# Layer norm, linear attention and a gated FFN on one core: weight blocks rounded later, tiles 1 to 5 normalised on DVE, two roots in one power, the last chunk in two DVE steps

## The chip, the cores and the metric

The kernel runs on one core of a Trainium2 chip. The metric is the device time of one execution in microseconds (us). The engines are TensorE (PE), VectorE (DVE), ScalarE (ACT), GpSimd (POOL) and SyncE (SP, which only issues DMAs here). They run side by side, each in the order of its own program, and wait for one another by semaphores. Tensors lie in SBUF, products come out in PSUM. PSUM is written out by hand as two banks of `ring_a`, four of `ring_b`, one bank `turn` for transposes and one `sums` for small column sums.

## What is computed

```python
x = L0_attn_X                                # [2, 1024, 512] float32
xn = layernorm(x)
Q, K, V = split(xn @ W_in.T + b_in)          # 512 each
Q, K = rope(Q), rope(K)                      # first 256 features
A = sum over tokens of (K / |K|) * V
s = (A * Q) @ W_out.T + b_out + xn
fp8 = lambda w: w.astype(float8_e4m3fn)
gate = silu((xn @ fp8(gate_w)) * gate_scale) # inner width 1536
up = (xn @ fp8(up_w)) * up_scale
g = silu(((gate * up) @ fp8(down_w)) * down_scale)
out = x + s * g
```

## The kernel before

The 2048 tokens are 16 tiles of 128 (`NT`), eight to a batch, and 4 chunks of 512 (`NCH`). Nearly every product is made of 16-bit parts: an operand is split in a high half and a low half, and two or three products are added up.

**The head** loads tile 0 and the K weights, makes the squares of the four K weight blocks, sums them over partitions with PE, derives a scale and splits the weights: ACT the high halves (`weight_high`), DVE the low halves (`weight_low`).

**The K stage** is a loop over the 16 tiles. Step t on PE: the K product of tile t (`k_tile`, 12 products of 512 columns), the transposes of tile t + 2 into `turn` (`transposes`, both halves), and the Gram products of tile t − 3 (`gram`, 12 products into the four `ring_b` banks, which add up over a batch). On DVE, step t takes K out of PSUM (`take_k`), makes the statistics of tile t + 4, the low half of normalised tile t + 3 (`xn_low`), rounds weight blocks (`quantise`), and makes the low half and the running sum of K tile t − 1 (`k_low`, `add_k`). On ACT it is the high half and the full normalisation of tile t + 3 (`xn_high`, `normalise`), the sum of squares of K tile t (`square_k`), the emptying of `turn` for tile t + 2 (`evacuate_turned`), the high half of K tile t − 1 (`k_high`), and the first half of work on weight blocks (`scale_up`). POOL rotates K tile t − 1 (`rotate_k`, four operations), then raises the variance of tile t + 4 (`rsqrt_var`) and the sum of squares of K tile t (`norm_k`) to the power −1/2. `rotate_k(t)` waits until `add_k` is done with tile t − 1. At step 10 DVE multiplies the four banks of batch 0 with V's weights (`take_gram`), and PE's Gram products of tile 8 wait for each bank.

**Weight blocks.** FFN weights come in nine pieces of four blocks (36 blocks). For each ACT makes squares (of gate and up only) and a scaled copy, and DVE rounds it in two operations. How many blocks come in which step stands in the tables `UP` (ACT) and `ROUND` (DVE). Six scaled copies fit. A raw buffer is loaded anew when its piece is rounded (three buffers, in the order of `PIECES`).

**After the K stage** PE makes the four Q products of chunk 0 between the last Gram products, then for each chunk: 12 blocks of a gate and an up product (8 products of 512 columns each), the next chunk's Q, the down product and the output product. In the first chunk `gate_up(0)` also carries rounding, the scale of A (`scale_a`) and the FFN scales 1 and 2 (`ffn_scale`). For these PE sums columns over partitions (`sum_partitions`), after block 1 for A, after 2 for scale 1 (`f1`), after 6 for scale 2 (`f2`). PE's sum waits for DVE's `add_squares` of that name and for DVE to have taken the sum before. In chunk 0 the low half of the fused block is made by POOL.

**The end.** `take_out` makes `out = (product * inv + xb) * gg + xf`, in three DVE operations for the last chunk; for earlier chunks POOL does the third (`finish`). `xb` is normalised x plus the output bias.

Of the kernel before, what the change touches and what calls it, by code (L numbers as in the profile page):

```python
# [7 lines left out]
P = 128  # L8
B, S, D, I = 2, 1024, 512, 1536
KC = D // P  # L10
# [37 lines left out]
NX = 8  # L48
# [7 lines left out]
ROUND_END = [4]  # L56
ROUND = ROUND_K + ROUND_POST + ROUND_GU + ROUND_Q + ROUND_END
UP_K = [0] + [1] * 8 + [0] * 6 + [1]
UP_POST = [2, 2, 1, 1]
UP_GU = [2, 2, 1, 1, 2, 1, 1, 1, 0, 1, 0, 1]  # L60
# [29 lines left out]
def build(nc, x, w_qk_t, w_v, b_qc, b_k, b_vc, w_out_t, b_out, gate_w, up_w, down_w, gate_s, up_s, down_s,  # L90
          cos_f, sin_f, cos_t, sin_t, out):
    with ExitStack() as ctx:
# [30 lines left out]
        veps = sb("veps", [P, NT])  # L123
        rstd = sb("rstd", [P, NT])
# [32 lines left out]
        ksq = sb("ksq", [P, NT])  # L157
        krn = sb("krn", [P, NT])
# [7 lines left out]
        mhalf = sb("mhalf", [P, 1])  # L166
# [44 lines left out]
        xn_ready = sem("xn_ready")  # L211
# [40 lines left out]
        xb_ready = sem("xb_ready")  # L252
        y_ready = sem("y_ready")
# [22 lines left out]

        def wait_xn_low(eng, t):

            eng.wait_ge(xn_lo_ready, t + 1)

        def squares_place(key):

            kind, n = key
            if kind in "gu":
                return (wg if kind == "g" else wu)[:, :, n * D:(n + 1) * D]
            return split_of(kind)[0]

# [40 lines left out]
        def _(sp):  # L328
# [21 lines left out]
            def store(t):  # L350
                sp.wait_ge(out_ready, t + 1)
# [23 lines left out]
            for t in range(10, 13):  # L375
                load_x(t)
            load_piece(("g", 1))
            for t in range(13, NT):
                load_x(t)
# [12 lines left out]
            for n in range(3):  # L392
                sp.wait_ge(out_stored[n], 16 * len(range(n, NT, 3)))

        @block.gpsimd
        def _(pool):
# [16 lines left out]
            def rsqrt_var(t):  # L413
                pool.wait_ge(stats_ready, t + 1)
                n = done(pool.tensor_scalar(veps[:, t:t + 1], mv[:, t, 1:2], LN_EPS, 1.0, ALU.add, ALU.mult))
                pool.wait_ge(pool_done, n)
                pool.tensor_tensor(rstd[:, t:t + 1], veps[:, t:t + 1], mhalf[:, 0:1], ALU.pow).then_inc(rstd_ready, 1)
# [4 lines left out]
            def norm_k(t):  # L422
                pool.wait_ge(ksq_ready, t + 1)
                n = done(pool.tensor_tensor(krn[:, t:t + 1], ksq[:, t:t + 1], mhalf[:, 0:1], ALU.pow))
                pool.wait_ge(pool_done, n)
# [49 lines left out]

            def finish(t):
# [13 lines left out]
            for t in range(NT):  # L490
                if t:
                    rotate_k(t - 1)
                if t + TPC < NT:
                    rsqrt_var(t + TPC)
                norm_k(t)
            rotate_k(NT - 1)
            rotate_q(0)
            for j in range(NCH):
# [7 lines left out]
                if j < NCH - 1:  # L506
                    for t in range(j * TPC, (j + 1) * TPC):
                        finish(t)

        @block.scalar  # L510
        def _(act):
            def xn_high(t):
                act.wait_ge(shift_ready, t + 1)
                act.wait_ge(stats_ready, t + 1)
                if t >= NX:
                    act.wait_ge(gram_full, KC * (t - NX + 1))
# [3 lines left out]
            def normalise(t):  # L520
                act.wait_ge(xn_hi_ready, t + 1)
                nc.scalar.activation(x_in[:, t % TPC, :], x_in[:, t % TPC, :], ACT.Identity,
                                     bias=shift[:, t:t + 1], scale=rstd[:, t:t + 1]).then_inc(xn_ready, 1)

            def evacuate_turned(t):
                act.wait_ge(turned, t + 1)
                j, c = t // TPC, (t % TPC) * P
                nc.scalar.activation(xt_hi[:, j, :, c:c + P], turn[:, 0, :, :], ACT.Copy)
                nc.scalar.activation(xt_lo[:, j, :, c:c + P], turn[:, 1, :, :], ACT.Copy).then_inc(xt_ready, 1)
# [21 lines left out]
            def weight_high(kind, k0=0, k1=KC):  # L551
# [3 lines left out]
                act.wait_ge(split_squares_ready, {"k": 2, "q": 6, "o": 10}[kind])  # L555
# [91 lines left out]
            normalise(0)  # L647
            sum_squares("k", 2)
            evacuate_turned(0)
            weight_high("k")  # L650
            xn_high(1)
            normalise(1)
            xn_high(2)
            normalise(2)
# [41 lines left out]
        def _(dve):  # L696
# [15 lines left out]

            def xn_low(t):
# [558 lines left out]
```

## Time and profile before

| what | value |
|---|---|
| median of 3 runs | 462.55 us (461.54 to 462.75) |
| the profiled execution | 462.19 us, its span 460.4 us |
| PE busy | 430.1 us, 93% |
| DVE, ACT, POOL busy | 247.7, 220.6, 176.1 us |
| K stage | 12.8 to 107 us of the span |
| gate and up of chunk 0 | 129.6 to 173.9 us |

All times are of one profiled execution and count from the start of its span. A timeline row gives start, duration, engine, line, operation, output and inputs, and in brackets how long the engine was idle before and on whom it waited last. Operations of one engine overlap a little, so the distance of two starts can be less than a duration. Busy time of DVE, ACT and POOL lies mostly beside PE's, and only counts where PE waits for it.

### The profile page before, as it was taken

The numbers are of one execution on the slowest core, as the hardware profiler recorded it, in microseconds if no ns is written. First come the engines' busy times: TensorE is split into PE (matmuls) and PEld (weight loads), VectorE is DVE, ScalarE is ACT, GpSimd is POOL, SyncE is SP. The second block draws the span as 40 slices with busy tenths as digits, with TensorE's granted clock in tenths as the row PEclk, the third lists the DMA queues.
The fourth block names the chain that finished last, engine by engine and source line by source line (L and its number), as shares of the span: only waits on it lengthen the run. The fifth ranks groups of instructions, "written<-read, shape, count | busy, mean of one in ns | idle before, by whom it ended". The sixth has DMA issues, their size and how long they took to land.

```text
span 460.4 us, 5764 instructions
## 1 busy us (share of the span) xinstructions
PE 430.1 (93%) x2070; PEld 198.7 (43%) x2078; DVE 247.7 (54%) x396; ACT 220.6 (48%) x402; POOL 176.1 (38%) x216
## 2 busy tenths in 40 slices
PE   1889898799998999899999999999999999999995
PEld 1334354344453444344444444444444444444442
DVE  4779988855849996855345201434540134364126
ACT  5998887643686747761344341023534101353310
POOL 2698899766633436615100090210007212000400
PEclk9999999899999999999999999999999999999999
DMA  8771425002122222023200000230000004000002
GB/s 276 248 275 49 138 65 210 0 3 91 14 79 91 92 93 93 0 91 108 76 1 0 1 0 0 70 114 2 0 0 1 0 29 154 1 0 0 1 0 92
DMA packets 15435, 29.47 MB, mean 64 GB/s; under 512 B 1712, under 2 KB 1712, under 8 KB 15408
## 3 DMA queue, kind: packets, MB, share of 16 engines
q1 hardware_dynamic: 15408, 29.12, 19.3%
q8 instruction: 16, 0.26, 0.2%
q14 instruction: 11, 0.09, 0.1%
HBM read 24.92 MB, written 4.19 MB: 63 GB/s over the span
## 4 chain that ended last, share of the span: by engine, by line
PE 62%; ACT 2%; DVE 1%; issue 1%; DVEq 0%; ACTq 0%
PE ring_b L1111 24%; PE ring_a L1111 21%; PE ring_b L1183 9%; PE ring_b L1182 8%; ACT yy L548 1%; ACT wd L564 1%; ACT wo_hi L535 1%; DVE wd L825 0%; DVE msum L821 0%; DVE yy L969 0%; DVE yy L973 0%; DVE yy L977 0%; PE sums L1095 0%; DVE wu L825 0%; DVE ssqp L734 0%
## 5 line engine op out<-in xcount | busy, mean ns | idle before, releaser
L611 ACT ACTIVATE work<-ring_a,ngs 128x512 f32<-128x512 f32 x48 | 33.0, 687 | 109.5 <-PE ring_a L1111 109.3
L1183 PE MATMUL ring_b<-wd,fu 128*128 128x512 bf16 x192 | 72.8, 379 | 0.4
L1111 PE MATMUL ring_b<-xt_hi,wu 128*128 128x512 f16 x192 | 72.8, 379 | 0.0
L1111 PE MATMUL ring_b<-xt_lo,wu 128*128 128x512 f16 x192 | 72.8, 379 | 0.0
L1111 PE MATMUL ring_a<-xt_lo,wg 128*128 128x512 f16 x192 | 72.8, 379 | 0.0
L1111 PE MATMUL ring_a<-xt_hi,wg 128*128 128x512 f16 x192 | 72.7, 379 | 0.0
L1182 PE MATMUL ring_b<-wd,fu 128*128 128x512 bf16 x184 | 69.7, 379 | 1.5 <-ACT wd L564 1.5
L923 DVE TENSOR_TENSOR fu<-work,fu 128x512 f16<-128x512 f32 x36 | 24.9, 692 | 63.8 <-ACT fu L617 63.8
L958 DVE TENSOR_TENSOR raw<-ring_b,ds_row 128x512 f32<-128x512 f32 x16 | 10.9, 690 | 70.4 <-PE ring_b L1183 70.4
L1111 PE MATMUL ring_b<-fu 128*128 128x512 f16 x192 | 45.7, 389 | 2.7 <-DVE ring_b L860 2.7
L917 DVE SCALAR_TENSOR_TENSOR work<-ring_b,nus,work 128x512 f32<-128x512 f32 x48 | 35.7, 745 | 14.8 <-PE ring_b L1111 14.8
L459 POOL TENSOR_TENSOR qtmp<-x_in,cosf 128x512 f32<-128x512 f32 x4 | 5.6, 1403 | 97.2 <-ACT x_in L590 97.2
L474 POOL TENSOR_TENSOR raw<-raw,bo_row 128x512 f32<-128x512 f32 x16 | 19.8, 1273 | 53.7 <-ACT raw L638 53.7
L1111 PE MATMUL ring_b<-wo_hi,table_or_y 128*128 128x512 f16 x128 | 38.7, 379 | 0.0
L617 ACT ACTIVATE fu<-work 128x512 f16<-128x512 f32 x48 | 29.8, 622 | 8.8 <-DVE work L917 8.8
L479 POOL TENSOR_TENSOR yy<-yy,raw 128x512 f32<-128x512 f32 x12 | 15.2, 1266 | 45.5 <-DVE yy L973 45.5
L643 ACT ACTIVATE raw<-raw 128x512 f32<-128x512 f32 x16 | 9.7, 625 | 47.1 <-DVE raw L958 47.1
L821 DVE SCALAR_TENSOR_TENSOR msum<-yy,raw 128x1024 f32<-128x1024 bf16 (+1 forms) x22 | 27.9, 1269 | 4.8 <-ACT yy L548 4.0
L1182 PEld LDWEIGHTS ring_b<-wd,fu 128*128 128x128 f16 x192 | 18.9, 98 | 24.4 <-ACT wd L564 1.9
L485 POOL TENSOR_TENSOR fu<-work,fu 128x512 f16<-128x512 f32 x12 | 17.8, 1484 | 29.6 <-ACT fu L617 29.6
L1111 PEld LDWEIGHTS ring_b<-fu 128*128 128x128 f16 x192 | 18.7, 100 | 24.2 <-issue 5.0
L1111 PEld LDWEIGHTS ring_a<-xt_hi,wg 128*128 128x128 f16 x192 | 19.1, 100 | 22.2
(131 smaller groups left out, 783.4 us busy)
## 6 DMA issues: line engine op xcount, KB each, us to landing
x_in<-x SPq DMA_DIRECT2D x16, 256.0 KB, 2.8
raw<-x SPq DMA_DIRECT2D x16, 256.0 KB, 2.8
out<-yy SPq DMA_DIRECT2D x16, 256.0 KB, 2.0
raw<-gate_w SPq DMA_DIRECT2D x3, 1024.0 KB, 5.7
raw<-up_w SPq DMA_DIRECT2D x3, 1024.0 KB, 5.7
raw<-down_w SPq DMA_DIRECT2D x3, 1024.0 KB, 5.4
raw<-w_qk_t SPq DMA_DIRECT2D x4, 256.0 KB, 4.6
raw<-w_qk_t SPq DMA_DIRECT2D x1, 1024.0 KB, 7.2
```

The lines of the kernel that those rows point to most:

```text
L474: pool.tensor_tensor(xb[:, t % TPC, :], xb[:, t % TPC, :], bo_row[:, :], ALU.add).then_inc(xb_ready, 1)
L479: pool.tensor_tensor(yy[:, t % 3, :], yy[:, t % 3, :], xf[:, t % TPC, :], ALU.add).then_inc(out_ready, 1)
L485: pool.tensor_tensor(fu_lo[:, i, :], fuse[:, n % 2, :], fu_hi[:, i, :], ALU.subtract)\
L611: nc.scalar.activation(silu_g[:, n % 2, :], ring_a[a % NA][:, :], ACT.Silu, scale=ngs[:, i:i + 1])\
L617: nc.scalar.activation(fu_hi[:, i, :], fuse[:, n % 2, :], ACT.Copy).then_inc(fu_hi_ready, 1)
L821: then(dve.scalar_tensor_tensor(added, big, MAGIC_MIN, raw_of(key)[:, k:k + width, :], ALU.max, ALU.add))
L917: dve.scalar_tensor_tensor(fuse[:, n % 2, :], ring_b[b % NB][:, :], nus[:, i:i + 1], silu_g[:, n % 2, :], ALU.mult, ALU.mult).then_inc(fus ...
L923: dve.tensor_tensor(fu_lo[:, i, :], fuse[:, n % 2, :], fu_hi[:, i, :], ALU.subtract)\
L958: dve.tensor_tensor(gg[:, t, :], ring_b[b % NB][:, :], ds_row[:, :], ALU.mult)\
L1111: last = pe.matmul(dst, lhs, rhs, start=start and n == 0, stop=stop and n == len(terms) - 1)
L1182: pe.matmul(dst[:, :], fu_hi[:, i, c:c + P], wd[:, i, :], start=(i == 0), stop=False)
L1183: last = pe.matmul(dst[:, :], fu_lo[:, i, c:c + P], wd[:, i, :], start=False, stop=(i == IB - 1))
```

## The change

- **Tables.** `ROUND_K` rounds eight blocks in the K stage, as before, but at steps 2, 4, 6, 8 and 12 to 15 in place of 2 to 9. `UP_K` scales ten in place of nine, at steps 1, 2, 4, 7, 11 to 14 and two at 15. `UP_POST`, `ROUND_GU` and `UP_GU` are dealt out anew with sums that fit.
- **The head.** DVE squares three of four K weight blocks, ACT one. The low half of tile 0 comes behind these. PE sums the squares before its first transposes.
- **Tiles 1 to 5** are normalised by one DVE operation in place (`normalise`, now in DVE's program), and ACT then copies the high half from it. The other tiles stay on ACT.
- **ACT's K step:** x, then weight blocks, then `square_k`, then `k_high`, and the transposed tile last.
- **POOL:** `norms(t)` makes both roots in one power on two columns, after epsilon was added for tile t + 4 and the sum of squares of K tile t has come.
- **DVE:** `add_squares("f0")`, `q_bound` and `ffn_scale(0)` move from steps 12 to 14 behind the K stage, with PE's sum after the second query. In `gate_up(0)` the two other FFN sums move one block later on both engines.
- **x loads:** all 16 tiles before piece `g 1`.
- **The last chunk:** POOL turns `xb` into `xb * gg + xf` (`gated_residual`), and DVE makes `(product * inv) * gg + xb`, in two operations. The last tile's product is made in two halves of 256 columns, the second in a bank of `ring_a`, and stored in two halves.

```diff
-ROUND_K = [0] * 2 + [1] * 8 + [0] * 6
+ROUND_K = [0, 0, 1, 0, 1, 0, 1, 0, 1, 0, 0, 0, 1, 1, 1, 1]
-ROUND_GU = [2, 2, 2, 2, 0, 2, 2, 0, 2, 0, 0, 2]
+ROUND_GU = [2, 0, 2, 2, 2, 2, 2, 0, 2, 0, 2, 0]
-UP_K = [0] + [1] * 8 + [0] * 6 + [1]
+UP_K = [0, 1, 1, 0, 1, 0, 0, 1, 0, 0, 0, 1, 1, 1, 1, 2]
...
+            def norms(t):
+
+                c = t + TPC
+                if c < NT:
+                    added = add_epsilon(c)
                 pool.wait_ge(ksq_ready, t + 1)
...
+                if c < NT:
+                    pool.wait_ge(pool_done, added)
+                    pool.tensor_tensor(roots[:, :, c], roots_in[:, :, c], mhalf[:, :], ALU.pow).then_inc(rstd_ready, 1)
+                    shift_of(c)
...
+            def normalise(t):
+                dve.wait_ge(rstd_ready, t + 1)
+                dve.wait_ge(stats_ready, t + 1)
+                dve.tensor_scalar(x_in[:, t % TPC, :], x_in[:, t % TPC, :], mv[:, t, 0:1], rstd[:, t:t + 1],
+                                  ALU.subtract, ALU.mult).then_inc(xn_by_dve, 1)
...
             for t in range(NT):
                 if t + LAG < NT:
                     xn_high(t + LAG)
-                    normalise(t + LAG)
+                scale_up(blocks_of(UP, t))
                 square_k(t)
+                if t:
+                    k_high(t - 1)
                 if t + 2 < NT:
                     evacuate_turned(t + 2)
-                if t:
-                    k_high(t - 1)
-                scale_up(blocks_of(UP, t))
...
-                        if i == 1:
+                        if i == 2:
                             add_squares("f1")
-                        if i == 5:
+                        if i == 6:
                             add_squares("f2")
...
+                        dve.scalar_tensor_tensor(yy[:, t % 3, cols], bank[:, cols], inv[:, y:y + 1],
+                                                 gg[:, t % TPC, cols], ALU.mult, ALU.mult).then_inc(y_ready, 1)
+                        dve.wait_ge(y_ready, t + h + 1)
+                        dve.wait_ge(xbg_ready, t - j * TPC + 1)
+                        dve.tensor_tensor(yy[:, t % 3, cols], yy[:, t % 3, cols], xb[:, t % TPC, cols], ALU.add)\
```

ACT in step 1 of the K stage, before and then now. `xt` is the transposed tile 3, `square` the sum of squares of K tile 1, `wg` and `yy` one weight block, the last `fu<-work` the high half of K tile 0:

```order
L517 ACTIVATE fu<-x_in,shift,rstd 128x512
L522 ACTIVATE x_in<-x_in,shift,rstd 128x512
L571 ACTIVATE square,ksq<-work 128x512
L528 ACTIVATE xt_hi<-turn 128x4x128
L529 ACTIVATE xt_lo<-turn 128x4x128
L579 ACTIVATE fu<-work,krn 128x512
L544 ACTIVATE wg,ssq<-raw 128x512
L548 ACTIVATE yy<-raw 128x512
```

```order
L561 ACTIVATE fu<-x_in 128x512
L594 ACTIVATE wg,ssq<-raw 128x512
L598 ACTIVATE yy<-raw 128x512
L621 ACTIVATE square,roots_in<-work 128x512
L629 ACTIVATE fu<-work,roots 128x512
L577 ACTIVATE xt_hi<-turn 128x4x128
L577 ACTIVATE xt_lo<-turn 128x4x128
```

The weight block and the K high half have moved ahead of the transposed tile, and the second normalising operation is gone.

DVE in blocks 4 to 6 of the first chunk's gate and up stage, before and then now. `work<-ring_b` is the fused product of one block, `msum` and the `wg` or `wu` behind it the rounding of two weight blocks, `ssqp` the input of the sum for `f2`:

```order
L917 SCALAR_TENSOR_TENSOR work<-ring_b,nus,work 128x512 x2
L821 SCALAR_TENSOR_TENSOR msum<-yy,raw 128x1024
L825 SCALAR_TENSOR_TENSOR wu<-yy,msum 128x2x512
L734 TENSOR_REDUCE ssqp<-ssq 128x2
L904 SCALAR_TENSOR_TENSOR table_or_y<-x_in,asc,table_or_y 128x512
L917 SCALAR_TENSOR_TENSOR work<-ring_b,nus,work 128x512
```

```order
L970 SCALAR_TENSOR_TENSOR work<-ring_b,nus,work 128x512
L874 SCALAR_TENSOR_TENSOR msum<-yy,raw 128x1024
L878 SCALAR_TENSOR_TENSOR wg<-yy,msum 128x2x512
L970 SCALAR_TENSOR_TENSOR work<-ring_b,nus,work 128x512
L874 SCALAR_TENSOR_TENSOR msum<-yy,raw 128x1024
L878 SCALAR_TENSOR_TENSOR wu<-yy,msum 128x2x512
L957 SCALAR_TENSOR_TENSOR table_or_y<-x_in,asc,table_or_y 128x512
L970 SCALAR_TENSOR_TENSOR work<-ring_b,nus,work 128x512
L874 SCALAR_TENSOR_TENSOR msum<-yy,raw 128x1024
L878 SCALAR_TENSOR_TENSOR wu<-yy,msum 128x2x512
L787 TENSOR_REDUCE ssqp<-ssq 128x2
```

Two roundings of two blocks each now stand in blocks 4 and 6 ahead of the `f2` input, where block 4 had none and block 6 came behind it.

## Rows read from the trace of the kernel before

**Rows 1.** PE's waits, whole span: total us, times, longest.
```profile
PE turn L1079 <- ACT xt_lo L529: 7.2, 7, 1.9
PE ring_b L1111 <- DVE ring_b L860: 2.7, 1, 2.7
PE sums L1095 <- DVE a_root L739: 1.4, 1, 1.4
PE sums L1095 <- DVE ssqp L734: 0.5, 1, 0.5
```

**Rows 2.** Timeline of PE in the K stage: transposes and one Gram group.
```profile
21.18 0.61 PE L1079 MATMUL turn<-ident,fu 128*128 128x128 f16 x8
...
29.35 0.61 PE L1079 MATMUL turn<-ident,fu 128*128 128x128 f16 x8 [1.84 <-ACT xt_lo L529]
29.79 2.75 PE L1111 MATMUL ring_b<-fu 128*128 128x512 f16 x12
...
80.34 0.61 PE L1079 MATMUL turn<-ident,fu 128*128 128x128 f16 x8 [1.13 <-ACT xt_lo L529]
83.63 4.44 PE L1111 MATMUL ring_b<-fu 128*128 128x512 f16 x12 [2.68 <-DVE ring_b L860]
...
90.50 0.61 PE L1079 MATMUL turn<-ident,fu 128*128 128x128 f16 x8
...
96.12 0.61 PE L1079 MATMUL turn<-ident,fu 128*128 128x128 f16 x8
```

**Rows 3.** Timeline of POOL, one K step: rotations and powers.
```profile
26.95 0.72 POOL L440 TENSOR_TENSOR work<-work,table_or_y 128x256 f32<-128x256 f32 x1
...
30.76 0.56 POOL L417 TENSOR_TENSOR rstd<-veps,mhalf 128x1 f32<-128x1 f32 x1
...
31.71 0.99 POOL L424 TENSOR_TENSOR krn<-ksq,mhalf 128x1 f32<-128x1 f32 x1
...
33.10 0.73 POOL L440 TENSOR_TENSOR work<-work,table_or_y 128x256 f32<-128x256 f32 x1
```

**Rows 4.** Timelines of ACT and DVE, K steps 1 to 3.
```profile
27.53 0.61 ACT L571 ACTIVATE square<-work 128x512 bf16<-128x512 f32 x1
...
30.11 0.72 ACT L579 ACTIVATE fu<-work,krn 128x512 f16<-128x512 f32 x1 [0.91 <-POOL work L445]
...
31.87 0.80 ACT L517 ACTIVATE fu<-x_in,shift,rstd 128x512 f16<-128x512 f32 x1
...
25.64 0.49 DVE L843 TENSOR_SCALAR k_sum<-work,krn 128x512 f32<-128x512 f32 x1
26.06 0.73 DVE L834 SCALAR_TENSOR_TENSOR work<-ring_a,inv,bk_row 128x512 f32<-128x512 f32 x1
...
27.73 1.18 DVE L716 TENSOR_TENSOR fu<-x_in,fu 128x512 f16<-128x512 f32 x1
...
31.53 0.75 DVE L846 SCALAR_TENSOR_TENSOR k_sum<-work,krn,k_sum 128x512 f32<-128x512 f32 x1
```

**Rows 5.** Timeline of DVE, gate and up of chunk 0, blocks 2 to 4.
```profile
140.58 0.74 DVE L917 SCALAR_TENSOR_TENSOR work<-ring_b,nus,work 128x512 f32<-128x512 f32 x1
...
142.94 1.23 DVE L821 SCALAR_TENSOR_TENSOR msum<-yy,raw 128x1024 f32<-128x1024 bf16 x1
...
145.41 0.75 DVE L917 SCALAR_TENSOR_TENSOR work<-ring_b,nus,work 128x512 f32<-128x512 f32 x1
...
147.72 1.22 DVE L821 SCALAR_TENSOR_TENSOR msum<-yy,raw 128x1024 f32<-128x1024 bf16 x1
149.03 2.01 DVE L825 SCALAR_TENSOR_TENSOR wg<-yy,msum 128x1024 f16<-128x1024 bf16 x1
```

**Rows 6.** Chain that ended last, one gate product: start, us, what.
```profile
160.06 1.73 PE ring_a L1111 x8
```

**Rows 7.** Timeline of DVE after the last product.
```profile
455.39 0.75 DVE L969 SCALAR_TENSOR_TENSOR yy<-ring_b,inv,raw 128x512 f32<-128x512 f32 x1 [0.38 <-PE ring_b L1111]
...
456.90 0.69 DVE L977 TENSOR_TENSOR yy<-yy,raw 128x512 f32<-128x512 f32 x1
```

More of the change, by code:

```diff
@@ L275, in col_of, with normal_by_dve, wait_normal @@
             return n if n < BQ_COL else n + 1
+        def normal_by_dve(t):
+            return 1 <= t <= 5
+        def wait_normal(eng, t):
+            same = sum(normal_by_dve(n) == normal_by_dve(t) for n in range(t + 1))
+            eng.wait_ge(xn_by_dve if normal_by_dve(t) else xn_by_act, same)
         def wait_xn_low(eng, t):
@@ L350, in store @@
             def store(t):
+                if t == NT - 1:
+                    for h in range(2):
+                        sp.wait_ge(out_ready, t + h + 1)
+                        cols = half_of(h)
+                        sp.dma_start(out[t * P:(t + 1) * P, cols], yy[:, t % 3, cols]).then_inc(out_stored[t % 3], 16)
+                    return
                 sp.wait_ge(out_ready, t + 1)
@@ L374, in _ @@
             sp.dma_start(wv[:, :, :], w_v.rearrange("(m p) e -> p m e", p=P)).then_inc(wv_landed, 16)
-            for t in range(10, 13):
+            for t in range(10, NT):
                 load_x(t)
             load_piece(("g", 1))
-            for t in range(13, NT):
-                load_x(t)
             load_row(ds_row, down_s, out_rows_landed)
@@ L474, in residual, with gated_residual @@
                 pool.tensor_tensor(xb[:, t % TPC, :], xb[:, t % TPC, :], bo_row[:, :], ALU.add).then_inc(xb_ready, 1)
+            def gated_residual(t):
+                pool.wait_ge(xb_ready, t + 1)
+                pool.wait_ge(g_ready, t + 1)
+                n = done(pool.tensor_tensor(xb[:, t % TPC, :], xb[:, t % TPC, :], gg[:, t % TPC, :], ALU.mult))
+                pool.wait_ge(pool_done, n)
+                pool.tensor_tensor(xb[:, t % TPC, :], xb[:, t % TPC, :], xf[:, t % TPC, :], ALU.add)\
+                    .then_inc(xbg_ready, 1)
             def finish(t):
@@ L508, in _ @@
                         finish(t)
+                else:
+                    for t in range(j * TPC, (j + 1) * TPC):
+                        gated_residual(t)
         @block.scalar
@@ L1195, in output @@
                     c = t * P
-                    terms = []
-                    for m in (2, 3, 0, 1):
-                        hi, lo = y_hi[:, m, c:c + P], y_lo[:, m, c:c + P]
-                        terms += [(hi, wo_hi[:, m, :]), (hi, wo_lo[:, m, :]), (lo, wo_hi[:, m, :])]
-                    products(dst[:, :], terms).then_inc(b_full, 1)
+                    last = j == NCH - 1 and t == TPC - 1
+                    for h, cols in enumerate([half_of(h) for h in range(2)] if last else [slice(0, D)]):
+                        if h:
+                            pe.wait_ge(silu_ready, IB * NCH)
+                            dst = ring_a[0]
+                        terms = []
+                        for m in (2, 3, 0, 1):
+                            hi, lo = y_hi[:, m, c:c + P], y_lo[:, m, c:c + P]
+                            terms += [(hi, wo_hi[:, m, cols]), (hi, wo_lo[:, m, cols]), (lo, wo_hi[:, m, cols])]
+                        products(dst[:, cols], terms).then_inc(b_full, 1)
+            sum_partitions("k")
             transposes(0)
-            sum_partitions("k")
             for t in range(NT):
```

143 lines of the change are left out of this document (83 added, 60 removed).

## The prediction

> **What bounds the kernel now.** I read the waits of PE first, because PE is busy nearly throughout, then PE's own timeline, then the queues that it waits for, and last the end of the kernel. PE waits in few places [rows 1]: seven times for ACT's copy of a transposed tile (7.2 us together), once for a freed Gram bank (2.7 us), and twice for the small column sums of the FFN scales (1.4 and 0.5 us). The reader is to see in PE's timeline [rows 2] that in an undisturbed K step the transposes of two successive tiles are 5.62 us apart (90.50 to 96.12), while from tile 5 to tile 13, eight steps, 50.99 us pass (29.35 to 80.34), 6.03 more than eight times 5.62. The next step is the worst: 80.34 to 90.50 is 10.16 us. It holds the bank's wait of 2.68 us, and the twelve products behind it, which take 2.75 us elsewhere, take 4.44 us, since PE had done only one set of transposes in the 4.4 us before.
>
> Who is late? POOL. Its K step [rows 3] runs from the rotation at 26.95 to the next at 33.10, 6.15 us with no idle time: four rotation operations, and between them two powers (0.56 and 0.99 us) with three small operations. A POOL step of 6.15 us against a PE step of 5.62 accumulates a lag; by step 10 DVE, which needs POOL's rotated K for its low half, comes to the Gram bank a good step late. So POOL bounds steps 3 to 10, and through it comes the bank's wait. After the K stage PE is nearly unbroken until the last product, and DVE's last three operations and the store stand alone.
>
> **Part 1, one power in place of two, and its new wait.** Removed per step for tiles 0 to 11 is one power; taking the dearer away and its gap makes the POOL step 6.15 − 1.07 = 5.08 us, the cheaper 6.15 − 0.6 = 5.5. Whether a power on two columns costs more than on one no row shows; both existing ones have one column at 0.56 and 0.99, so I bound it by these and take 0.56 to 0.99. Either end is below 5.62. The power now waits for the square of tile t too, behind which the normalisation root of tile t + 4, its shift and then the rotation of K are queued. The loop that cannot be shortened is then: rotation 3.16 us (26.95 to 30.11), high half, low half and sum to 32.28 (31.53 + 0.75), next rotation, together 5.35 to 5.5 us [rows 3, 4]. That is just under PE's 5.62, so PE becomes the bound again, with little to spare.
>
> **Part 2, tiles 1 to 5 on DVE, and the transposed tile last on ACT.** Up to the transposes of tile 3 (before: 21.18 [rows 2]) I expect no change: the K scale comes some 0.9 us earlier, because its squares no longer stand behind the first low half, but ACT's high half of tile 3 now waits until DVE has taken K tile 0, made the statistics and normalised, and gives this back. Then it gets worse. Step 1: ACT copies tile 4 at 22.3 after DVE's normalisation (0.49 us, by the like operation at 25.64), then has a weight block, 31.87 − 30.11 − 0.63 = 1.13 us, a square (0.61) and the K high half (0.63) before it may empty the transposes, 0.96: 22.3 + 0.55 + 1.13 + 0.61 + 0.65 + 0.96 = 26.2. Before, the square came at once and emptying right behind it. DVE gets the low half of K tile 0 at 25.25, its sum until 26.35, then takes K tile 2 and makes statistics (1.67 us from 26.06 to 27.73) and normalises tile 5 at 28.4. Only then ACT: 28.4 + 0.55 + 1.13 + 0.61 + 0.63 + 0.96 = 32.3 [rows 4]. PE has no Gram products in these steps to cover it; its transposes of tile 5 move from 29.35 to 32.3, **3.0 us lost**. From tile 6 on the Gram products (2.6 us more work for PE) cover ACT's new order: emptying ends some 4.7 us at most after the K tile, needed at 5.6.
>
> From 32.3, eight PE steps at 5.62 give 77.3; I add 1.2 us for step 7, in which DVE carries the small row scales (2.5 us) and POOL's loop has no slack to catch up. Transposes of tile 13 then start at 78.5 (before 80.34). Weight blocks are now rounded in every second of these steps and four after step 11, so DVE, which had one in each of steps 2 to 9, is no further bound.
>
> **Part 3, the Gram bank.** With K tile 10 done at 72.9, DVE has its step's work until 78.1 and frees the first bank at 78.8; PE asks for it at 78.95. No wait, no low clock, and the next transposes at 78.5 + 5.62 = 84.1, against 90.50. **K stage: 6.4 us gained, net**; behind it both run at PE's pace. The margin is 0.15 us, so this is where the forecast is soft.
>
> **Part 4, the gate and up stage of chunk 0.** The sums that PE makes for the second and third FFN scale stand one block later, but so do DVE's inputs to them, and DVE gets a pair of weight blocks in each of blocks 2 to 6 with no pause (before: none in block 4). DVE's work from the end of block 2's up product to the second of these inputs [rows 5]: products and scale of A until the first pair 2.36 (140.58 to 142.94); five pairs at 2.47 (142.94 to 145.41) = 12.35; block 3 with its scale 2.31 (145.41 to 147.72); three more products 2.0; one low half of Y 0.7; sums 0.2; together 19.9. POOL's fuse operation collides with it: in the pair at 147.72 the second operation took 2.01 us, where I take 1.23 without, 0.8 more. Four collisions give 3.0 more, 22.9. PE's own time for the same stretch is five blocks of 2 × 1.73 [rows 6] and two small sums, 17.7. DVE never rests there, so PE must idle between 2.2 and 5.2 us; before it idled 1.4 + 0.5. The loss is 0.3 to 3.3 us. Since every block has its POOL operation I take the upper part, **2.8 us lost**. Collisions as rows show them are part of the sum. A rule stands behind them. The Trainium skill, "SBUF — State Buffer", section "Who interferes with whom", says that a DVE operation with two SBUF inputs, or one in a two-port mode, and a GpSimd operation that reads SBUF exclude each other for their whole length; the trace agrees with its 2.01 us. By that rule every new normalisation on DVE (0.49 us) also blocks POOL, five times, 2.5 us at the worst, and speaks against this change.
>
> **Part 5, the end.** Before: the last product ends just ahead of 455.39, three DVE operations end at 457.59, the span closes at 460.4 with the store [rows 7]. Now the last tile is made in two halves; only the second follows PE, with two DVE operations of half width: no row has this shape, so bounds are half (0.38 + 0.35) and full (0.75 + 0.69); a fixed part will stay, I take 0.42 + 0.38 + 0.1 between. End at 456.3, **1.3 us gained**, plus 0.1 for a half-size store; bounds 0.7 to 1.7. The two POOL operations per tile of the last chunk (1.3 us each by the width of those it has) are done 5 us before they are needed. Products of 256 columns could cost PE up to 0.3 more.
>
> **Sum.** −6.4 + 2.8 − 1.4 = −5.0 against the profiled execution's 462.19 us: 457.2. It stands 0.36 below the median of the runs, 462.55; added, 457.6.
>
> **Rivals.**
> A. The Gram bank's wait stays. POOL's loop or DVE's in-order step is 0.2 us longer than I made it, eight steps carry it to 1.6 us, DVE frees the bank late, and PE's products behind it run at the low clock again (1.7 us, 4.44 against 2.75). For it: margin 0.15. Against: DVE has one block in two steps now. Cost 1 to 3.3; time 458.6 to 460.9.
> B. Low clock at the start. PE idles 2.0 us before the transposes of tile 4 and 3.0 before those of tile 5; before, the clock fell after 1.13 + 2.68 of idle, and not after 1.84. Cost 1.7; time 459.3. Partly hidden by later waits.
> C. Slower than before: DVE's and ACT's serial order in steps 0 to 3 is the bound, and POOL does not gain, since its power now waits for the square behind the weight block. The loop then runs through ACT: normalisation, block, square, power, rotation, high half. It decides if the K step from 3 to 10 stays above 6.2 us: then the stage is 3.0 us late at tile 5 and gets nothing back; 3.0 + 2.8 − 1.4 = +4.4, so 467. Against it: from tile 6 ACT is idle over a microsecond a step.
> D. The gate and up stage without collisions: 0.3 in place of 2.8; time 455.1. By the skill's rule in "SBUF — State Buffer" every overlap costs in full, so this needs DVE and POOL to miss each other; the port rule's own result is the upper price, 458.1.
>
> **How the numbers follow.** Forecast as summed 0.40; D or a stronger K stage 0.16; A 0.18; B 0.14; C or something like it 0.12. The range runs from D with a K stage 1.5 better, 453.6, to A with the upper price of part 4, 461.8. Faster than 461.2, that is by over 0.3%, which is about what a measurement of this kernel can tell from no change: 0.40 + 0.16 + 0.14 and most of A, with some left for errors in two parts at once: 0.77. Within 0.3%: 0.12. Slower: 0.11.
>
> **What would show it.** Right: PE's transposes of tile 5 near 32.3, no idle time before the Gram products of step 11, its waits for the two small sums 3 to 5 us together, DVE's last operation under 1 us behind PE. Wrong: ACT's copy of tile 5 not waiting for DVE (part 2 too dear); a low granted clock near 33 (B) or 80 (A); POOL's K step above 5.7 with idle time before the power (C).

## The result: 459.1 us, and the profile after

The changed kernel takes 459.1 us (median of 5 runs, 458.12 to 460.47). The kernel before, on the same chip, takes 462.06 (5 runs, 461.54 to 462.75). The ratio is 0.994, with a 95% interval of 0.9916 to 0.9963, so it is faster by 0.4 to 0.8%. 457.6 was forecast, with a range of 453.6 to 461.8. The profiled execution took 459.05 us with a span of 457.3; before it was 462.19 with 460.4.

First PE's waits of the kernel after, whole span (total us, times, longest), against [rows 1]:

```profile
PE sums L1166 <- DVE ssqp L787: 11.3, 3, 8.6
PE turn L1150 <- ACT xt_lo L577: 6.6, 4, 2.9
```

Of the 11.3 us, 8.6 is the start of the kernel; the FFN sums keep 2.7. The wait for the Gram bank is gone. The waits for transposed tiles are fewer and longer. PE's timeline of the K stage tells where, against [rows 2] (transposes of tiles 3 to 6, 13, 14 and 15, and the first Gram group; the last line is of the windows view, from 34 to 42 us, with the granted clock in the column before the last two):

```profile
22.19 0.61 PE L1150 MATMUL turn<-ident,fu 128*128 128x128 f16 x8 [0.63 <-ACT xt_lo L577]
27.77 0.61 PE L1150 MATMUL turn<-ident,fu 128*128 128x128 f16 x8 [2.38 <-ACT xt_lo L577]
33.91 1.01 PE L1150 MATMUL turn<-ident,fu 128*128 128x128 f16 x8 [2.94 <-ACT xt_lo L577]
34.71 3.98 PE L1182 MATMUL ring_b<-fu 128*128 128x512 f16 x12
41.12 0.61 PE L1150 MATMUL turn<-ident,fu 128*128 128x128 f16 x8
...
80.64 0.61 PE L1150 MATMUL turn<-ident,fu 128*128 128x128 f16 x8
86.27 0.61 PE L1150 MATMUL turn<-ident,fu 128*128 128x128 f16 x8
91.90 0.61 PE L1150 MATMUL turn<-ident,fu 128*128 128x128 f16 x8
...
34.00:42.00 8.00, 8.00 (x43) 4.03 (x43) 4.46 (x9) 6.81 (x14) 7.07 (x13) 0.80 0.36 140
```

The reader is to see three things. Tile 5 comes at 33.91, 4.56 us later than before. Its transposes take 1.01 in place of 0.61 us and the Gram group behind them 3.98 in place of 2.75: PE runs at 1.2 GHz (granted clock 0.50 from 33.8 to 37.2, which gives the mean of 0.80 over 34 to 42), and tile 6 follows after 7.21 in place of 5.62 us. From 41.12 on, nine sets come at a distance of 5.62 to 5.76 us with no idle time in front of any, so PE sets the pace, and tile 14 comes at 86.27 against 90.50. The K stage ends 4.23 us earlier.

Why tile 5 is late stands in the timelines of ACT and DVE (ACT's copy of the high half, DVE's normalisation of tile 5), against [rows 4]:

```profile
29.25 0.53 DVE L763 TENSOR_SCALAR x_in<-x_in,mv,roots 128x512 f32<-128x512 f32 x1
...
29.81 0.63 ACT L561 ACTIVATE fu<-x_in 128x512 f16<-128x512 f32 x1 [2.19 <-DVE x_in L763]
30.35 0.61 ACT L594 ACTIVATE wg<-raw 128x512 f16<-128x512 f32 x1
...
32.09 0.71 ACT L629 ACTIVATE fu<-work,roots 128x512 f16<-128x512 f32 x1
32.70 0.57 ACT L577 ACTIVATE xt_hi<-turn 128x512 f16<-128x512 f16 x1
33.18 0.58 ACT L577 ACTIVATE xt_lo<-turn 128x512 f16<-128x512 f16 x1
```

ACT stands 2.19 us for DVE, then does the copy, a weight block, the square and the K high half, and only then empties `turn`, at 33.76.

In the gate and up stage of chunk 0, the sum for `f1` waits 2.22 us (`f2` waits 0.55). Ahead of its input DVE has a pair of rounding operations, the second of them beside a POOL operation (2.00 us in place of 1.23). DVE's, POOL's and PE's timelines, against [rows 5]:

```profile
138.45 1.23 DVE L874 SCALAR_TENSOR_TENSOR msum<-yy,raw 128x1024 f32<-128x1024 bf16 x1
139.77 2.00 DVE L878 SCALAR_TENSOR_TENSOR wu<-yy,msum 128x1024 f16<-128x1024 bf16 x1
141.69 0.15 DVE L787 TENSOR_REDUCE ssqp<-ssq 128x2 f32<-128x8 f32 x1
...
139.33 1.35 POOL L528 TENSOR_TENSOR fu<-work,fu 128x512 f16<-128x512 f32 x1 [2.43 <-ACT fu L667]
...
141.89 0.38 PE L1166 MATMUL sums<-ssqp,ones 128*128 128x2 f32 x2 [2.22 <-DVE ssqp L787]
...
143.00 0.62 PE L1182 MATMUL ring_a<-xt_hi,wg 128*128 128x512 f16 x1
143.41 0.63 PE L1182 MATMUL ring_a<-xt_lo,wg 128*128 128x512 f16 x1
...
146.40 0.39 PE L1182 MATMUL ring_b<-xt_hi,wu 128*128 128x512 f16 x1
146.63 0.38 PE L1182 MATMUL ring_b<-xt_lo,wu 128*128 128x512 f16 x1
```

From 143.00 to 146.40 eight products come 0.43 us apart, elsewhere 0.215: the low clock again, 1.7 us lost. From the sum over tokens to the first down product that waits, the stage lasts 67.72 us against 64.80.

At the end, DVE's timeline against [rows 7]. PE's last product ends at 454.08, the span at 457.26, 3.18 us later, where it was 5.04:

```profile
454.12 0.48 DVE L1040 SCALAR_TENSOR_TENSOR yy<-ring_a,inv,raw 128x256 f32<-128x256 f32 x1 [0.19 <-PE ring_a L1182]
454.63 0.43 DVE L1044 TENSOR_TENSOR yy<-yy,raw 128x256 f32<-128x256 f32 x1
```

The account: −4.23 (K stage) + 2.92 (gate and up) − 1.86 (end) = −3.17; the two profiled executions differ by 3.14.

### The profile page after: what moved, and what is told of

Read it like the earlier page. It is cut to its first block, busy times and chain, and to the rows that moved or that the text cites. A ratio compares the mean times of both kernels' runs of the same rounds, so it can differ in the third digit from the quotient of the medians.

```text
span 457.3 us, 5802 instructions
## 1 busy us (share of the span) xinstructions
PE 431.8 (94%) x2082; PEld 201.2 (44%) x2090; DVE 247.6 (54%) x401; ACT 215.7 (47%) x395; POOL 180.6 (39%) x212
## 4 chain that ended last, share of the span: by engine, by line
PE 62%; ACT 2%; DVE 1%; issue 1%; DVEq 0%; ACTq 0%
PE ring_b L1182 24%; PE ring_a L1182 21%; PE ring_b L1254 9%; PE ring_b L1253 8%; ACT yy L598 1%; ACT wd L614 1%; ACT wo_hi L585 1%; DVE wd L878 0%; DVE msum L874 0%; PE sums L1166 0%; DVE yy L1040 0%; DVE yy L1044 0%; DVE wu L878 0%; DVE ssqp L787 0%; DVEq L873 0%
## 5 line engine op out<-in xcount | busy, mean ns | idle before, releaser
L1182 PE MATMUL ring_b<-wo_hi,table_or_y 128*128 128x512 f16 (+1 forms) x128 | 37.6, 372 | 0.0
L874 DVE SCALAR_TENSOR_TENSOR msum<-yy,raw 128x1024 f32<-128x1024 bf16 (+1 forms) x22 | 26.7, 1212 | 6.8 <-ACT yy L598 6.3
L1182 PEld LDWEIGHTS ring_b<-xt_hi,wu 128*128 128x128 f16 x192 | 19.0, 99 | 23.6 <-issue 0.8
L1182 PEld LDWEIGHTS ring_b<-xt_lo,wu 128*128 128x128 f16 x192 | 18.9, 99 | 23.0 <-issue 0.8
L528 POOL TENSOR_TENSOR fu<-work,fu 128x512 f16<-128x512 f32 x12 | 16.7, 1388 | 31.3 <-ACT fu L667 31.3
```

The lines of the kernel that those rows point to most:

```text
L528: pool.tensor_tensor(fu_lo[:, i, :], fuse[:, n % 2, :], fu_hi[:, i, :], ALU.subtract)\
L874: then(dve.scalar_tensor_tensor(added, big, MAGIC_MIN, raw_of(key)[:, k:k + width, :], ALU.max, ALU.add))
L1182: last = pe.matmul(dst, lhs, rhs, start=start and n == 0, stop=stop and n == len(terms) - 1)
```

## The experiments

Each kernel was timed in turns with the kernel before on its own chip, whose median there was 462.49 to 462.86 us. "K stage" below is PE's time from the sum of squares of the K weights to the sum over tokens, "gate and up" that from there to the first down product that waits, both from one profiled execution. Before they are 118.25 and 64.80 us, after 115.01 and 67.72.

Two things in the K stage's figure are not the loop's doing. With the new head the sum of squares stands 3.9 us ahead of the first K product, with the old one 3.3. And every execution begins slowly: the first products lie 0.43 us apart (elsewhere 0.215) for 3.1 to 6.1 us, although the granted clock of the view stands at 1.00 there. So the text also gives the time **from tile 2**, from the start of its transposes to the sum over tokens, which leaves nearly all of both out: 109.73 us before, 105.19 after. The kernel before with the new end alone, whose K stage has the same program as before, gave 109.75.

**One power alone**, put into the kernel before.

```diff
-                if t + TPC < NT:
-                    rsqrt_var(t + TPC)
-                norm_k(t)
+                norms(t)
```

> The kernel before with one part of the change alone: POOL makes both roots in one power on two columns, which now waits for the square of the K tile. Theory (POOL bounds the K step): POOL's step falls below PE's 5.62 us, the wait for the Gram bank (2.7 us) and the low clock behind it are gone, the transposes of tile 14 start at 84 to 85.5 instead of 90.5, and the time is about 456 to 457, better than the whole change, because the early transposes stay where they were. Rival (the gain needs the rounding spread over later steps): DVE still rounds a block in each of steps 2 to 9 and comes late to the bank, the wait stays above 1 us and the gain is under 2 us. Rival C of the prediction (the power now waits for the square): the step stays above 6.2 us, no gain.

459.87 us, ratio 0.9935 (0.991 to 0.9961), K stage 116.29, from tile 2 107.31. The bank's wait stayed, 2.26 us, with 4.25 us for the products behind it. The steps from tile 5 to tile 8 were 6.0 us, not 5.6. POOL's timeline of one such step, without idle time, shows why (6.02 from 41.89 to 47.91, where the like step before took 6.16):

```profile
41.89 0.52 POOL L415 TENSOR_SCALAR roots_in<-mv 128x1 f32<-128x1 f32 x1
42.56 0.72 POOL L435 TENSOR_TENSOR roots<-roots_in,mhalf 128x2 f32<-128x2 f32 x1
43.38 0.76 POOL L419 TENSOR_SCALAR shift<-mv,roots 128x1 f32<-128x1 f32 x1
...
46.09 0.87 POOL L459 TENSOR_TENSOR work<-work 128x128 f32<-128x128 f32 x1
46.93 0.89 POOL L460 TENSOR_TENSOR work<-work 128x128 f32<-128x128 f32 x1
47.91 0.52 POOL L415 TENSOR_SCALAR roots_in<-mv 128x1 f32<-128x1 f32 x1
```

**The power, and the tables of the K stage** (with what they need: `f0` behind the K stage, the x loads ahead), in the kernel before.

```diff
-ROUND_K = [0] * 2 + [1] * 8 + [0] * 6
+ROUND_K = [0, 0, 1, 0, 1, 0, 1, 0, 1, 0, 0, 0, 1, 1, 1, 1]
-UP_K = [0] + [1] * 8 + [0] * 6 + [1]
+UP_K = [0, 1, 1, 0, 1, 0, 0, 1, 0, 0, 0, 1, 1, 1, 1, 2]
```

> The kernel before with the one power, and the rounding in every second K step with four blocks behind step 11 (with it the first FFN scale behind the K stage and the x loads ahead of piece g 1). The head, ACT's order, ACT's normalisation, the gate and up stage and the end are those of before. With one power alone the K stage took 116.3 us (118.3 before) and the bank's wait was still 2.3 us. Theory (DVE's rounding in each of steps 2 to 9 keeps the K step at 6.0 and the bank late): steps fall to 5.62, the bank's wait falls under 1.6, no low clock behind it, K stage 114.5, time 458. Rival (the bank's wait is the POOL loop's alone): K stage stays at 116 and time at 459.9.

457.3 us, ratio 0.988 (0.9849 to 0.9912), K stage 112.50: of the 5.75 us gained, 1.96 come with the power and 3.79 with the tables (from tile 2, 103.91: 2.42 and 3.40). The bank's wait is 1.53 us, with no low clock behind it. In the whole kernel the two steps are alike, 2.6 us each by the medians, since the tables cost 0.84 us in the gate and up stage (65.64 for 64.80), most of it a new wait of 0.65 us for a `ring_b` bank at 125.85. POOL's timeline of a step in which DVE rounds nothing, and DVE's beside its last two rotation operations:

```profile
40.70 0.51 POOL L413 TENSOR_SCALAR roots_in<-mv 128x1 f32<-128x1 f32 x1
...
44.90 0.88 POOL L457 TENSOR_TENSOR work<-work 128x128 f32<-128x128 f32 x1
45.74 0.45 POOL L458 TENSOR_TENSOR work<-work 128x128 f32<-128x128 f32 x1
46.27 0.19 POOL L413 TENSOR_SCALAR roots_in<-mv 128x1 f32<-128x1 f32 x1
...
44.77 0.69 DVE L727 TENSOR_TENSOR fu<-x_in,fu 128x512 f16<-128x512 f32 x1 [0.47 <-ACT x_in L533]
46.97 0.75 DVE L862 SCALAR_TENSOR_TENSOR fu<-work,roots,fu 128x512 f16<-128x512 f32 x1 [1.51 <-ACT fu L590]
```

The rotation operation beside DVE's low half takes 0.88 us here too. The one behind it takes 0.45 with DVE idle, and 0.89 in the kernel with the power alone, where DVE began a low half at 45.96 and a rounding at 46.57. The POOL step is 5.57 us (40.70 to 46.27) in place of 6.02, and that 0.44 is nearly the whole difference: it stood behind DVE's rounding. The step before this one takes 5.53, so POOL is faster than PE's 5.62. The Trainium skill, "SBUF — State Buffer", section "Who interferes with whom", says that a DVE operation with two SBUF inputs and a GpSimd one that reads SBUF contend for one shared port; the trace agrees, with 0.45 against 0.89.

**ACT's old order** in the kernel after.

```diff
-                scale_up(blocks_of(UP, t))
                 square_k(t)
-                if t:
-                    k_high(t - 1)
                 if t + 2 < NT:
                     evacuate_turned(t + 2)
+                if t:
+                    k_high(t - 1)
+                scale_up(blocks_of(UP, t))
```

> The changed kernel with ACT's K step in its old order: square, transposed tile, K high half, weight blocks. Theory (ACT's order loses at the start): the transposes of tile 5 start at 32, not 33.9, since DVE's normalisation of tile 5, at 29.3, does not move; the idle time ahead of them stays near 3 us, so the low clock may stay; 1.9 us gained against the changed kernel, about 457.2. Rival (order alone is the cause): they go back to 29.4 and 4.5 us are gained. Rival (the order was needed later): K steps above 5.62 us appear behind tile 6, and it is slower than the changed kernel.

459.77 us, ratio 0.9941 (0.9922 to 0.996): no change against the kernel after. Tile 5 came at 31.48, 2.4 us earlier, but 0.6 of that is a shorter slow start (tile 2 at 17.82 for 18.37). The K stage was 0.66 shorter, and from tile 2 it is the same, 105.17. Three waits came in place of what the start gave: 0.89 for the Gram bank at 79.81, then 0.54 and 0.65.

**All tiles normalised on ACT** in the kernel after.

```diff
-            return 1 <= t <= 5
+            return False
...
-            normalise(1)
...
-            normalise(2)
```

> The changed kernel with tiles 1 to 5 normalised by ACT in two operations, as the others are. Theory (the start is held by ACT waiting for DVE's normalisation): the four waits of ACT for DVE (1.6, 1.6, 1.6 and 2.2 us) go, the transposes of tile 5 start near 31 instead of 33.9, the idle time before them is shorter and the low clock goes; 456 to 456.6. Rival (ACT is the bound, and the second operation of 0.85 us per tile costs what DVE's cost): they start at 34 or later, no gain or a loss of 1 us.

458.41 us (10 runs, 457.88 to 462.51), ratio 0.9919 (0.9897 to 0.9941). Tile 5 waited 0.47 in place of 2.94 us; the K stage lasted 113.68, from tile 2 103.63. Tile 5 itself came at 33.72, hardly earlier than 33.91, as this execution's first K product came 1.0 us later; counted from that product it is 1.2 us earlier. The clock still fell in the K stage, from 28.5 on, behind a wait of 2.01 us at tile 4. The profiled execution is that of 462.51 us, the slowest of the ten: its clock fell once more, at `f2`, for 6.8 us. So how often the clock falls differs between executions of one kernel.

**The old gate and up stage** in the kernel after (`UP_POST` and `UP_GU` likewise, and PE's sums one block earlier).

```diff
-ROUND_GU = [2, 0, 2, 2, 2, 2, 2, 0, 2, 0, 2, 0]
+ROUND_GU = [2, 2, 2, 2, 0, 2, 2, 0, 2, 0, 0, 2]
-                        if i == 2:
+                        if i == 1:
                             add_squares("f1")
-                        if i == 6:
+                        if i == 5:
                             add_squares("f2")
```

> The changed kernel with the first gate and up stage as before: both tables of that stage, the places of the three small sums and of DVE's inputs. Theory (the stage lost by the new order of rounding, 67.7 us from the token sum to the second part of the down product, against 64.8 before and 64.8 with one power alone): the stage takes 64.8 us again, the waits for the sums are 1.4 and 0.5, there is no low clock; about 456.2. Rival (the blocks moved from steps 2 to 9 to later steps load the stage whatever its order): the stage stays above 66.5, and under 1.2 us is gained against the changed kernel.

456.72 us, ratio 0.985 (0.9812 to 0.9888). Gate and up 65.25, 2.47 less than in the kernel after, with waits of 1.40 and 0.47 and no low clock in the stage. The new stage costs about 2.5 us.

**Inputs of the sums ahead of the rounding of their block** in the kernel after.

```diff
-                        quantise(blocks_of(ROUND, POST + i))
                         if i == 2:
                             add_squares("f1")
                         if i == 6:
                             add_squares("f2")
+                        quantise(blocks_of(ROUND, POST + i))
```

> The changed kernel with the inputs of the two FFN sums (DVE's small reductions in blocks 2 and 6 of the first gate and up stage) ahead of that block's rounding and not behind it. Theory (PE waits for two blocks' rounding that the sum does not need, and the wait costs the clock): waits of 2.2 and 0.55 us go, the twelve products at the low clock behind the first (1.7 us) too; 4 to 4.5 us gained, about 454.8. Rival (DVE's whole work bounds this stage): the wait moves to a later product of the stage, as a wait for a fused block, and under 1.5 us is gained. Rival (the low clock comes anyway): 2.7 gained, a low stretch stays.

459.19 us, ratio 0.9925 (0.9905 to 0.9944), gate and up 68.16. PE's timeline shows `f1` without a wait and what came in its place:

```profile
139.51 0.28 PE L1166 MATMUL sums<-ssqp,ones 128*128 128x2 f32 x2
...
142.03 0.38 PE L1182 MATMUL ring_b<-xt_hi,wu 128*128 128x512 f16 x1 [0.49 <-DVE wu L878]
...
156.67 0.38 PE L1166 MATMUL sums<-ssqp,ones 128*128 128x2 f32 x2 [2.40 <-DVE ssqp L787]
...
159.99 0.58 PE L1182 MATMUL ring_b<-xt_hi,wu 128*128 128x512 f16 x1 [0.37 <-DVE wu L878]
```

The long wait and the low clock behind it moved from `f1` to `f2`; 0.49 + 2.40 + 0.37 is more than the 2.22 + 0.55 before. It is the sum of DVE's work ahead of `f2` that PE waits for, not the place of one operation.

**ACT's order, the normalisation and gate and up all as before**: the edits of three experiments together.

> The changed kernel with three parts undone: ACT's K step in its old order, tiles 1 to 5 normalised by ACT, the first gate and up stage as before. What stays is the one power, rounding in every second K step and four blocks after step 11, the new head and the end. Theory (the three parts undone cost, the rest gains): transposes of tile 5 near 29.4, K steps of 5.62 from tile 6, a bank wait of at most 1 us, the stage at 64.8; about 452. Rival (the new order of ACT and DVE's normalisation were what let the K steps run at PE's pace): steps of 6.0 us and the bank wait come back as with one power alone, about 456.

456.5 us, ratio 0.9853 (0.9822 to 0.9885), K stage 114.45, from tile 2 104.81, gate and up 65.63. Tile 5 came at 30.45, 3.5 us earlier than in the kernel after, and the clock did not fall behind the slow start, yet the K stage is only 0.56 shorter. PE's timeline of tile 9 and of the Gram group of step 11 shows it given back:

```profile
54.86 0.61 PE L1148 MATMUL turn<-ident,fu 128*128 128x128 f16 x8 [1.36 <-ACT xt_lo L577]
...
79.71 2.75 PE L1180 MATMUL ring_b<-fu 128*128 128x512 f16 x12 [1.60 <-DVE ring_b L913]
```

**PE's two waits filled** in the kernel after, with 12 products whose result nobody reads ahead of the transposes of tiles 4 and 5.

```diff
+                if t in (2, 3):
+                    if t == 2:
+                        pe.wait_ge(sum_taken, 1)
+                    for n in range(12):
+                        pe.matmul(sums[:, 128:512], wi_hi[:, n % KC, D:D + P], xt_hi[:, 0, n % KC, 0:384], start=True, stop=True)
```

> The changed kernel with 12 products of 384 columns, whose result nobody reads, on PE ahead of the transposes of tiles 4 and 5, where PE waits 2.4 and 2.9 us for ACT. They take about 1.9 us each, inside the waits. Theory (the low clock at 33.9 comes from these waits and costs 1.6 us): the low stretch at the start is gone, the transposes of tile 5 start where they did, and those of tile 6 come 5.6 us and not 7.2 behind them; 1.6 us gained in a run where the changed kernel has the low stretch. Rival (the cost is ACT's lateness, not the clock): tile 6 comes 7.2 us behind tile 5 again and nothing is gained.

458.72 us, ratio 0.9902 (0.987 to 0.9935), K stage 114.33, from tile 2 104.64. PE's timeline, with the added products:

```profile
30.52 2.11 PE L1286 MATMUL sums<-xt_hi,wi_hi 128*128 128x384 f16 x12
33.62 0.61 PE L1150 MATMUL turn<-ident,fu 128*128 128x128 f16 x8 [0.99 <-ACT xt_lo L577]
39.24 0.61 PE L1150 MATMUL turn<-ident,fu 128*128 128x128 f16 x8
```

Tile 5 is as late as ever, but the clock stayed at 2.4 GHz and tile 6 followed after 5.62 us. So the low clock behind the wait costs 1.6 us there. Of these 0.5 to 0.7 reach the end of the stage: a new wait of 0.55 us stands at 62.52.

**The end alone**, put into the kernel before (the diff of the last chunk ahead of the prediction).

> The kernel before with the end of the change alone: gated residual on POOL, two DVE operations for the last chunk, the last tile in two halves. Theory (the end gains what lies between PE's last product and the end of the span, 3.2 us against 5.0): 1.9 us gained, about 460.6, nothing else moves. Rival (PE pays for half-width products, or POOL's work delays others): under 1 us.

460.71 us (10 runs, 459.15 to 462.7), ratio 0.9955 (0.9933 to 0.9978): 2.0 us by the medians.

**The kernel after with normalisation on ACT and the old gate and up stage**, ACT's new order kept.

> The changed kernel with two parts undone, DVE's normalisation of tiles 1 to 5 and the new first gate and up stage; ACT's new order is kept. From the runs so far the K stage, counted from PE's first column sum to the token sum, took 113.7 us with ACT normalising and the new order, 114.5 with ACT normalising and the old order, 115.0 as changed. Theory (the new order on ACT is good from tile 6 on, by 0.7 us): K stage 113.7, the gate and up stage 65.3, time 455.3 to 455.8, a little faster than with all three parts undone (456.5). Rival (the difference of the K stages was scatter): 456.5 as well.

455.35 us (454.95 to 455.95), ratio 0.9837 (0.981 to 0.9864), K stage 113.66, from tile 2 103.60, gate and up 65.27. It is faster than both kernels. In the K stage waits of 0.36 and 0.52 us are left at tiles 9 and 10, where DVE makes the row scales, and the clock fell once, behind a wait of 2.01 us at tile 4. Against the kernel with all three parts as before it differs in ACT's order alone. There the wait for the Gram bank was 1.60 us. Here there is none, and from tile 2 the stage is 1.2 us shorter. The times say the same less surely: 455.35 for 456.5, with intervals of the ratios that overlap. PE's timeline of tile 13 and the Gram group behind it, and DVE's freeing of the first bank:

```profile
78.76 0.61 PE L1148 MATMUL turn<-ident,fu 128*128 128x128 f16 x8
79.21 2.75 PE L1180 MATMUL ring_b<-fu 128*128 128x512 f16 x12
...
77.76 0.69 DVE L913 SCALAR_TENSOR_TENSOR ring_b<-ring_b,wv 128x512 f32<-128x512 f32 x1
```

The bank is free at 78.45, 0.76 us before PE asks.

**The same, and the row scales in step 13** in place of step 5 (the square of the Q bias stays in step 5).

```diff
-                if t == 5:
+                if t == 13:
                     row_scales()
```

> The kernel of the last run with DVE's small row scales (about 2.5 us) moved from K step 5 to step 13; only the square of the Q bias stays. Theory (in every form of the K stage PE waits 0.4 to 1.4 us for a transposed tile one or two steps after the row scales, which put DVE, and through it POOL's rotation, late): these waits near 55 to 63 us go; 0.5 to 1.4 us gained, about 454.8. Rival (the loop through POOL, ACT and DVE is slower than PE in every step, and the row scales only decide where it shows): the waits come a step or two later, under 0.3 us.

455.03 us (454.54 to 455.52), ratio 0.9828 (0.9802 to 0.9855). PE's timeline of tiles 9 and 10:

```profile
55.58 0.61 PE L1150 MATMUL turn<-ident,fu 128*128 128x128 f16 x8
...
61.21 0.61 PE L1150 MATMUL turn<-ident,fu 128*128 128x128 f16 x8
```

Both waits are gone, and the K stage is 112.74, from tile 2 102.68. By the medians 0.3 us, within the interval.

**Power, tables and end** in the kernel before: nothing of the new head, of ACT's order or of DVE's normalisation.

> The kernel before with one power, the K stage's blocks spread by the new tables (f0 behind the K stage, x loads ahead) and the new end; the old head, the old order of ACT, normalisation on ACT and the old gate and up stage. If the parts add up, this is the kernel with power and tables, 457.3 us, less the 1.9 to 2.0 us that the end alone gave: 455.3 to 455.5, the same as the best kernel so far within the scatter. Then the new head, ACT's new order and DVE's normalisation are worth nothing together. Rival: the new head or ACT's order is worth something once the end is in; then this kernel stays above 456. Profile: bank wait about 1.5 us at the Gram products of step 11 with no low clock behind it, K stage 112.5 us from the sum of squares to the sum over tokens.

456.06 us (455.81 to 456.76), ratio 0.9851 (0.9826 to 0.9877), K stage 113.57, from tile 2 104.19. This lies on the border between the two expectations. Its tile 5 came at 30.36, where the kernel without the end had 29.25, although the edit touches nothing there. The traces show where 0.8 of the 1.1 us lie: in both the first K product starts at 12.4 with the next ones 0.43 us apart, but that pace lasts until 15.5 us there and until 18.1 here, and tile 2 comes at 18.51 in place of 17.70. The other 0.3 is a longer wait for ACT at tile 4. The bank's wait is there as well, 1.52 us. The intervals of this kernel and of the best one overlap, so what the new head and ACT's order are worth together in time stays open; it is about 1 us by the medians.

## Where the prediction was right and where not

**Part 1, the power: the direction was right, the size was not.** POOL was the bound, and I took one power off its step while I held all else constant, 5.08 to 5.5 us. Alone it gave 6.02. The power on two columns cost 0.72 here, within the bounds, but the operations around it changed: the shift took 0.76 where it had taken 0.32 (why is not shown; both lie beside DVE operations), and a rotation operation 0.87 for 0.72. The loop falls under 5.62 with the new tables, at 5.53 and 5.57. I had named the tables only as taking load off DVE; they are about three fifths of the K stage's gain, through POOL.

**Part 2, the start: the mechanism was right, 1.6 us too small, and the net loss was overrated.** Tile 5 at 33.91 against 32.3: ACT's copy of it began at 29.81 and not at 28.4. From there my chain of copy, block, square, high half and emptying gave 3.9 us, and 3.95 it was; handing over to PE took 0.15 more. The 1.4 us were there one step before (the copy of tile 4 at 23.68 for 22.3), and tile 3 was already 1.0 us late, where I had expected no change. Part of that is a longer slow start in this execution: at tile 2, 0.6 us against the first K product. An earlier tile 5 is worth little: 2.4 us earlier gave 0.66, 3.5 earlier gave 0.56. The reserve of 1.2 us at the row scales was not drawn on in the kernel after, nor in that with ACT's old order. It was drawn on in full (1.36 to 1.38 at tile 9) in the three kernels whose tile 6 came 4.6 us or more earlier, and with 0.5 to 0.9 in those between. The late start and the row scales hide one another.

**Rival B, the low clock at the start, occurred**: 7.21 − 5.62 = 1.6 us there, as priced, 0.7 at the end of the stage.

**Part 3, the bank: right, with more margin than I gave it.** No wait: DVE frees the first bank at 79.95, PE asks at 81.09. It is not tile 13's being late (80.64 and not 78.5) that saves it. In the kernel with the row scales in step 13 tile 13 came at 78.23, before my 78.5, and the margin was still 0.73 us. What decides is ACT's order: each kernel with the new one has no wait, each with the old one has it, 0.89 to 1.60 us with the new tables and 2.26 to 2.68 with the old. In two pairs that order is the only edit. I had booked ACT's order as a cost of the start only. So the K stage gave 4.23 for 6.4: 1.6 for tile 5, 1.6 for the clock, less the 1.2 reserve, and 0.2 in steps slightly over 5.62. That is counted from the start of the span; from tile 2 the stage gained 4.54.

**Part 4, gate and up: 2.92 for 2.8, by another path.** I had PE wait 4.7 us, by DVE's backlog at the second sum. It waited 2.77: 2.22 at the first, with 0.55 at the second, and the low clock behind the first made 1.7. Against waits of 1.4 + 0.5 before, that is 0.9 + 1.7; about 0.3 is spread. That DVE's total is the bound is shown by the inputs put ahead. I had put no clock into this part: the wait was sized 1.9 us too large and the clock left out, so the size fitted by luck.

**Part 5, the end: 1.86 for 1.4**, beyond my upper bound of 1.7. The half operations took 0.48 and 0.43, near what I took, and DVE's part gave 1.26 for my 1.3. The miss is the store: from DVE's last operation to the end of the span 2.20 us pass, where it was 2.81, and I had put 0.1 for it. The products of 256 columns cost nothing that shows.

**The sum** was 1.8 us too optimistic on the profiled execution (−5.0 for −3.17): 2.2 too much in the K stage, 0.1 in gate and up, less 0.5 at the end. The time of 459.1 lies 1.5 us above the 457.6. Two slips of arithmetic do not bear on it: four collisions at 0.8 us are 3.1 to 3.2 and not 3.0, and rival A with the upper price of part 4 is 461.4 and not 461.8.

## What to carry over

When an engine bounds a loop, its own operations are not constants: look at the same operation in a step in which the neighbouring engine is quiet, before pricing the removal of one of them. Here spreading DVE's work did more for the K stage than the removal of a POOL operation (3.4 and 2.4 us from tile 2), though some of it was paid back in the next stage.

Before reading a difference of 1 us between two single profiles, find where they part. Here the slow start alone moved tile 2 by 0.8 us in two kernels with the same program up to there.

When a stage has two successive weak places, a gain at the first is paid only when the second is mended too; undo each part of a change alone before judging it. Here one of five parts cost 2.5 us of what the others gave, and leaving it and DVE's normalisation out made 455.35 us out of 459.1.

## What was unexpected of the hardware

- PE's clock fell to 1.2 GHz in stretches of 3.4 us, once 6.8, and not always within the wait: at tile 5 it fell at 33.8, just before PE resumed work (33.91), at `f1` 1.1 us after that (the sum at 141.89, the first slow product at 143.00), and in the kernel with all tiles normalised on ACT 0.5 us before a wait of 2.80 us ended. Waits of 2.01, 2.22, 2.26, 2.40, 2.68, 2.79 and 2.80 us led to one; 1.40, 1.76, 1.92 and 0.44 + 0.99 did not. One of 2.21 did in the kernel with ACT's old order and did not in the kernel with all tiles normalised on ACT. One of 2.38 at tile 4 did in two kernels, and in the kernel after only the next one, 2.94, was followed by it. So with waits of 2.2 to 2.4 us it goes by the execution.
- What a low stretch costs depends on who bounds it. At `f1` and after tile 5 it cost 1.6 to 1.7 us. In the kernel with the old gate and up stage it fell on the transposes of tile 4 instead (1.01 us from 28.83), and tile 5 followed after 6.13 us, as it did at full clock in the kernel after (27.77 to 33.91, 6.14): PE's wait for ACT became shorter by as much, 1.46 for 2.94 us.
- At the start PE's products lie 0.43 us apart, the pace of 1.2 GHz, for 3.1 to 6.1 us by the execution, while the granted clock in the view reads 1.00.
- POOL's shift on 128x1 took 0.26 to 0.87 us over all traces for the same work, and the power on two columns 0.71 to 1.12.
